# Splitting every store of a streaming row-scale kernel in two 4 MB halves, one moved ahead of the next load of `initial`, and moving the head of VectorE's loop

## The chip, the cores and the metric

The kernel runs on one core of a Trainium2 chip. The metric is the device time in microseconds (us) of one execution of the whole program, lower is better; the time before is the median of 3 runs. The profile comes from one execution of its own, whose time is given beside its span.

## What is computed

```python
def _L0_rec_ref(initial, X, alphas, bias):
    # initial, X: (16384, 2048) float32; alphas: (2048, 1); bias: (2048,)
    scale = X @ alphas
    return initial * scale + X + bias
```

Every row of X gives one number (its dot product with alphas), which scales the same row of `initial`; X and bias are added. `initial` and X are read once and the output is written once, 134.2 MB each.

## The kernel before

The 16384 rows are cut in 16 tiles of 1024 rows. In a tile each of the 128 partitions holds 8 consecutive rows, so that a whole tile is one contiguous run of 64 KB per partition in DRAM and half of it (4 rows of each partition, rows 0 to 3 or 4 to 7) one run of 32 KB. A half tile is 4 MB (the profile prints 4096.0 KB), a whole one 8 MB.

**Buffers.** X has one buffer, `x_halves`, of two halves, so a half can be loaded again as soon as the half's four rows are mixed. `initial` has two whole-tile slots, `init_tiles[:, s]` with s = n mod 2 for tile n. The result is written over `initial` in its slot and stored from there, so a slot takes the next `initial` only once its store has landed.

**VectorE (DVE).** Per half tile: four dot products of X rows with `alphas_all` (L173, each with a small read of the accumulator), two additions of the bias (L178), then four mixes `init = init * scale + x` (L191), each of which counts `mixes_done` up by one. Ahead of the dots stands a wait for the half of X (`x_loaded[h]`), ahead of the first half's mixes a wait for `initial` (`init_loaded[s]`). The loop runs over 8 passes of two tiles, and `LOOP_SLOT` (104) says at which instruction slot of VectorE's stream the head of this loop is placed. **GpSimd (POOL)** adds the bias to the other two rows of each half (L204). **PE** and **ACT** spread alphas and bias over the partitions at the start and are then done.

**SyncE (SP)** issues every large DMA, all on one queue (q1 in the profile), in an order written out by hand. `load_x` is L95, `load_init` L98, the whole-tile `store` L105, the last tile's store in three pieces (4 MB, 2 MB, 2 MB) L133, and L137 the last waits. In its loop, one turn for tile n does in this order: wait until the first half of tile n-1 is mixed; load X of tile n, half 0; wait until the store of tile n-2 has landed, whose slot is needed; load `initial` of tile n; wait until the second half of tile n-1 is mixed; load X of tile n, half 1; store tile n-1, both halves in one DMA.

Of the kernel before, what the change touches and what calls it, by code (L numbers as in the profile page):

```python
# [9 lines left out]
HALVES = 2  # L10

DVE_SHIFTS = 2
SLOTS = 2
# [1 line left out]
SPRAY = 16  # L15
PAD = 4
DMA_DONE = 16
LOOP_SLOT = 104


def rec_scale_program(nc, initial, X, alphas, bias, out):
# [9 lines left out]
    TILES = B // TILE_ROWS  # L31
    BANKS = D // BANK
    PASSES = TILES // SLOTS
    LAST = TILES - 1
# [7 lines left out]
    with ExitStack() as ctx:  # L42
        def sbuf(name, shape):
            return ctx.enter_context(nc.sbuf_tensor(name, shape, F32))

        def sem(name):
            return ctx.enter_context(nc.semaphore(name))

        x_halves = sbuf("x_halves", [PARTITIONS, HALVES, HALF_ROWS, D])
        init_tiles = sbuf("init_tiles", [PARTITIONS, SLOTS, ROWS, D])  # L50
# [17 lines left out]
        bias_ready = sem("bias_ready")  # L68
        x_loaded = [sem(f"x_loaded{h}") for h in range(HALVES)]
        init_loaded = [sem(f"init_loaded{s}") for s in range(SLOTS)]  # L70
        stored = [sem(f"stored{s}") for s in range(SLOTS)]
        last_stored = sem("last_stored")

        dotted = [[sem(f"dotted{h}_{r}") for r in range(HALF_ROWS)] for h in range(HALVES)]
# [3 lines left out]
        def tile_of(dram, n):  # L78
            return dram[bass.ds(n * TILE_ROWS, TILE_ROWS), :].rearrange("(p r) d -> p r d", p=PARTITIONS)

        def half(h):
            return slice(h * HALF_ROWS, (h + 1) * HALF_ROWS)
# [7 lines left out]
        @block.sync  # L90
        def _(sp):


            def load_x(n, h):
                sp.dma_start(x_halves[:, h], tile_of(X, n)[:, half(h)]).then_inc(x_loaded[h], DMA_DONE)  # L95

            def load_init(n, s):
                sp.dma_start(init_tiles[:, s], tile_of(initial, n)).then_inc(init_loaded[s], DMA_DONE)  # L98

            def wait_mixes(n, h):  # L100

                sp.wait_ge(mixes_done, n * ROWS + (h + 1) * HALF_ROWS)

            def store(n, s):
                sp.dma_start(tile_of(out, n), init_tiles[:, s]).then_inc(stored[s], DMA_DONE)  # L105

            load_x(0, 0)
            load_init(0, 0)
            load_x(0, 1)

            sp.wait_ge(bias_spread, BANKS)
            load_init(1, 1)
            wait_mixes(0, 0)
            load_x(1, 0)
            wait_mixes(0, 1)
            load_x(1, 1)
            store(0, 0)

            with sp.Fori(1, PASSES) as k:
                for s in range(SLOTS):  # L120
                    n = k * SLOTS + s
                    wait_mixes(k * SLOTS + (s - 1), 0)
                    load_x(n, 0)

                    sp.wait_ge(stored[s], k * DMA_DONE)
                    load_init(n, s)
                    wait_mixes(k * SLOTS + (s - 1), 1)
                    load_x(n, 1)
                    store(k * SLOTS + (s - 1), (s - 1) % SLOTS)

            for first, after in LAST_PIECES:
                sp.wait_ge(mixes_done, LAST * ROWS + after)
                sp.dma_start(tile_of(out, LAST)[:, first:after],  # L133
                             init_tiles[:, LAST % SLOTS, first:after]).then_inc(last_stored, DMA_DONE)
            for s in range(SLOTS):
                sp.wait_ge(stored[s], len(range(s, LAST, SLOTS)) * DMA_DONE)
            sp.wait_ge(last_stored, len(LAST_PIECES) * DMA_DONE)  # L137

        @block.tensor
# [12 lines left out]
        def _(dve):  # L152
# [3 lines left out]
            with nc.Fori(0, PASSES, engines=bass.OrderedEngineSet([dve.engine]),  # L156
                         head_slot={dve.engine: LOOP_SLOT}) as k:
                dve.wait_ge(alphas_spread, BANKS)
# [87 lines left out]
```

## Time and profile before

| what | value |
|---|---|
| median of 3 runs | 938.07 us (937.94 to 938.22) |
| the profiled execution's own time | 938.05 us |
| its span, first to last instruction | 936.3 us |
| VectorE busy | 793.0 us, 85% |
| GpSimd busy | 287.1 us, 31% |
| DMA queue q1 | 402.66 MB, 99.7% of 16 engines |

The span is what lies between the first and the last instruction; 1.75 us of the execution's own time lie around it. Busy shares are averages over the whole span. A DMA engine's time is that of its packets, so a share of 100% says that all 16 engines moved data all the time.

### The profile page before, as it was taken

To read this page: it belongs to the slowest core of one execution; us is meant where nothing else is said; L and a number is where in the kernel's file an instruction comes from. 1 tells how busy PE (TensorE), PEld (TensorE's weight loads), DVE (VectorE), ACT (ScalarE), POOL (GpSimd) and SP (SyncE) were. 2 spreads that over 40 slices of the span, in tenths; PEclk is the share of its full clock that TensorE was granted. 3 is DMA by queue.
4 is the path that set the end of the run, shared out by engine and by line. 5 is a ranking of instruction groups with operands and counts; after the bars stand their busy time and mean duration, and the time that the engine had idled before them with its cause. 6 is when DMAs were issued, how large, how long until landed. Compare 5 with 4: busy or idle time off the path is not lost.

```text
span 936.3 us, 980 instructions
## 1 busy us (share of the span) xinstructions
PE 14.0 (1%) x16; PEld 5.1 (1%) x16; DVE 793.0 (85%) x449; ACT 3.6 (0%) x5; POOL 287.1 (31%) x68
## 2 busy tenths in 40 slices
PE   5000000000000000000000000000000000000000
PEld 2000000000000000000000000000000000000000
DVE  2989999988897888979889798896988979889793
ACT  1000000000000000000000000000000000000000
POOL 1333333331233312333123332133321333213330
DMA  9999999999999999999999999999999999999998
GB/s 404 446 413 427 417 442 424 438 437 440 423 431 433 438 434 445 414 435 449 428 423 427 437 438 445 428 420 435 452 414 448 434 419 447 437 417 444 423 434 363
DMA packets 9539, 402.68 MB, mean 430 GB/s; under 512 B 1073, under 2 KB 1089, under 8 KB 1089
## 3 DMA queue, kind: packets, MB, share of 16 engines
q1 hardware_dynamic: 9504, 402.66, 99.7%
q10 hardware_dynamic: 34, 0.02, 0.0%
q14 instruction: 1, 0.01, 0.0%
HBM read 268.45 MB, written 134.22 MB: 430 GB/s over the span
## 4 chain that ended last, share of the span: by engine, by line
DMA 45%; DVE 40%; issue 3%; DVEq 1%; SPq 0%
DMA x_halves<-in_r_X_dram 45%; DVE products L173 16%; DVE init_tiles L191 13%; DVE x_halves L178 11%; DVEq L42 0%; DVE scales L173 0%; SPq L95 0%; DVEq L156 0%; DVEq L183 0%; DVEq L167 0%; DVEq L160 0%; DVEq L185 0%; DVEq L172 0%
## 5 line engine op out<-in xcount | busy, mean ns | idle before, releaser
L204 POOL TENSOR_TENSOR x_halves<-x_halves,bias_all 128x2048 f32<-128x2048 f32 x64 | 286.9, 4504 | 621.2 <-DVE scales L173 621.2
L173 DVE CUSTOM_DVE_ANT_0 products<-x_halves,alphas_all 128x2048 f32<-128x2048 f32 x128 | 293.9, 2296 | 79.7 <-DMA x_halves<-in_r_X_dram 59.9
L191 DVE SCALAR_TENSOR_TENSOR init_tiles<-init_tiles,scales,x_halves 128x2048 f32<-128x2048 f32 x128 | 292.4, 2346 | 48.7 <-DMA init_tiles<-in_r_initial_dram 46.5
L178 DVE TENSOR_TENSOR x_halves<-x_halves,bias_all 128x2048 f32<-128x2048 f32 x64 | 203.9, 3225 | 0.0
L173 DVE DVE_READ_ACCUMULATOR2_ANT scales<- 128x1 f32 x128 | 17.9, 140 | 0.0
L144 PE MATMUL alphas_all<-init_tiles,ones 1*128 1x512 f32 x8 | 7.2, 1072 | 2.6 <-DMA init_tiles<-in_L_rec_alphas_dram 2.6
L148 PE MATMUL products<-init_tiles,ones 1*128 1x512 f32 x8 | 7.0, 1056 | 0.0
L148 PEld LDWEIGHTS products<-init_tiles,ones 1*128 1x128 f32 x8 | 2.7, 332 | 4.2 <-issue 4.2
L144 PEld LDWEIGHTS alphas_all<-init_tiles,ones 1*128 1x128 f32 x8 | 2.5, 325 | 5.7 <-issue 5.7
L217 ACT COPY bias_all<-products 128x512 f32<-128x512 f32 x4 | 2.3, 585 | 11.7 <-PE products L148 11.7
L217 ACT ACT_TABLE_LOAD x1 | 1.3, 1283 | 1.9 <-issue 1.9
L153 DVE MEMSET ones<- 1x128 f32 x1 | 0.2, 165 | 0.8 <-PEq L233 0.8
L233 POOL MEMSET const-float32-0.0<- 128x1 f32 x1 | 0.1, 98 | 0.2 <-issue 0.2
L233 POOL MEMSET const-bfloat16-1.0<- 128x1 bf16 x1 | 0.1, 101 | 0.0
L233 POOL MEMSET const-uint8-127<- 128x1 uint8 x1 | 0.1, 101 | 0.0
L233 POOL MEMSET const-float32-1.0<- 128x1 f32 x1 | 0.1, 98 | 0.0
## 6 DMA issues: line engine op xcount, KB each, us to landing
x_halves<-in_r_X_dram SPq DMA_DIRECT2D x32, 4096.0 KB, 29.4
out_dram<-init_tiles SPq DMA_DIRECT2D x1, 4096.0 KB, 29.4
out_dram<-init_tiles SPq DMA_DIRECT2D x2, 2048.0 KB, 13.5
init_tiles<-in_r_initial_dram SPq DMA_DIRECT2D x16, 29.0
out_dram<-init_tiles SPq DMA_DIRECT2D x15, 51.7
init_tiles<-in_L_rec_alphas_dram ACTq DMA_DIRECT2D x1, 8.0 KB
init_tiles<-in_L_rec_bias_dram ACTq DMA_DIRECT2D x1, 8.0 KB, 6.8
```

The lines of the kernel that those rows point to most:

```text
L144: nc.tensor.matmul(alphas_all[:, b * BANK:(b + 1) * BANK], ones[:], alphas_row[:, b * BANK:(b + 1) * BANK], start=True, stop=True).then_in ...
L148: nc.tensor.matmul(products[:, b * BANK:(b + 1) * BANK], ones[:], bank_of_row(bias_row, b), start=True, stop=True).then_inc(bias_spread, 1)
L153: nc.vector.memset(ones[:], 1.0).then_inc(ones_ready, 1)
L173: nc.vector.tensor_tensor_reduce(out=products[:], in0=x_halves[:, h, r], in1=alphas_all[:], scale=1.0, scalar=0.0, op0=ALU.mult, op1=ALU.a ...
L178: nc.vector.tensor_tensor(x_halves[:, h, r], x_halves[:, h, r], bias_all[:], ALU.add).then_inc(shifted[h][r], 1)
L191: nc.vector.scalar_tensor_tensor(out=row, in0=row, scalar=scales[:, h, r:r + 1], in1=x_halves[:, h, r], op0=ALU.mult, op1=ALU.add).then_in ...
L204: nc.gpsimd.tensor_tensor(x_halves[:, h, r], x_halves[:, h, r], bias_all[:], ALU.add).then_inc(shifted[h][r], 1)
L217: nc.scalar.copy(bias_all[:, b * BANK:(b + 1) * BANK], products[:, b * BANK:(b + 1) * BANK]).then_inc(bias_ready, 1)
L233: nc = _bacc.Bacc("TRN2", target_bir_lowering=False, num_devices=1)
```

## The change

Each tile's store becomes two DMAs of 4 MB (runs of 32 KB per partition where there were runs of 64 KB), each with its own semaphore per slot. In the loop, half 0 of tile n-1 is stored right behind the load of X of tile n, half 0, that is ahead of the wait for the slot and of the load of `initial` of tile n; half 1 is stored where the whole store stood, behind X of tile n, half 1. The wait for a slot now waits for both halves of the store of tile n-2. The loop is one pass shorter, and the last two tiles (14 and 15) are written out: there both halves of the store stand behind X half 1, as the whole store did. The last tile's three pieces are as before. The head of VectorE's loop is placed at instruction 128 instead of 104; VectorE's instructions are the same.

```diff
-LOOP_SLOT = 104
+LOOP_SLOT = 128
...
-        stored = [sem(f"stored{s}") for s in range(SLOTS)]
+        stored = [[sem(f"stored{s}_{h}") for h in range(HALVES)] for s in range(SLOTS)]
...
-            def store(n, s):
-                sp.dma_start(tile_of(out, n), init_tiles[:, s]).then_inc(stored[s], DMA_DONE)
+            def store_half(n, s, h):
+                sp.dma_start(tile_of(out, n)[:, half(h)],
+                             init_tiles[:, s, half(h)]).then_inc(stored[s][h], DMA_DONE)
...
             wait_mixes(0, 0)
             load_x(1, 0)
+            store_half(0, 0, 0)
             wait_mixes(0, 1)
             load_x(1, 1)
-            store(0, 0)
-
-            with sp.Fori(1, PASSES) as k:
+            store_half(0, 0, 1)
+
+            def wait_slot(k, s):
+
+                for h in range(HALVES):
+                    sp.wait_ge(stored[s][h], k * DMA_DONE)
+
+            with sp.Fori(1, PASSES - 1) as k:
                 for s in range(SLOTS):
                     n = k * SLOTS + s
-                    wait_mixes(k * SLOTS + (s - 1), 0)
+                    before = k * SLOTS + (s - 1)
+                    wait_mixes(before, 0)
                     load_x(n, 0)
-
-                    sp.wait_ge(stored[s], k * DMA_DONE)
+                    store_half(before, (s - 1) % SLOTS, 0)
+                    wait_slot(k, s)
                     load_init(n, s)
-                    wait_mixes(k * SLOTS + (s - 1), 1)
+                    wait_mixes(before, 1)
                     load_x(n, 1)
-                    store(k * SLOTS + (s - 1), (s - 1) % SLOTS)
+                    store_half(before, (s - 1) % SLOTS, 1)
+
+            for n in range(TILES - SLOTS, TILES):
+                s = n % SLOTS
+                wait_mixes(n - 1, 0)
+                load_x(n, 0)
+                wait_slot(n // SLOTS, s)
+                load_init(n, s)
+                wait_mixes(n - 1, 1)
+                load_x(n, 1)
+                for h in range(HALVES):
+                    store_half(n - 1, (n - 1) % SLOTS, h)
...
             for s in range(SLOTS):
-                sp.wait_ge(stored[s], len(range(s, LAST, SLOTS)) * DMA_DONE)
+                for h in range(HALVES):
+                    sp.wait_ge(stored[s][h], len(range(s, LAST, SLOTS)) * DMA_DONE)
```

## Rows read from the trace of the kernel before

**Rows 1.** The page: busy time, DMA share by slice, GB/s, the queue.
```profile
PE 14.0 (1%) x16; PEld 5.1 (1%) x16; DVE 793.0 (85%) x449; ACT 3.6 (0%) x5; POOL 287.1 (31%) x68
...
DMA  9999999999999999999999999999999999999998
...
q1 hardware_dynamic: 9504, 402.66, 99.7%
```

**Rows 2.** Timeline of SP's DMA issues in the steady part: start, us taken.
```profile
806.20 0.33 SPq L95 DMA_DIRECT2D x_halves<-in_r_X_dram  x1
...
838.74 0.33 SPq L95 DMA_DIRECT2D x_halves<-in_r_X_dram  x1
...
858.43 0.33 SPq L98 DMA_DIRECT2D init_tiles<-in_r_initial_dram  x1
...
864.26 0.33 SPq L95 DMA_DIRECT2D x_halves<-in_r_X_dram  x1
864.69 0.38 SPq L105 DMA_DIRECT2D out_dram<-init_tiles  x1
```

**Rows 3.** Timeline of VectorE, same stretch; in brackets its idle time and what ended it.
```profile
839.10 2.30 DVE L173 CUSTOM_DVE_ANT_0 products<-x_halves,alphas_all 128x2048 f32<-128x2048 f32 x1 [0.55 <-DMA x_halves<-in_r_X_dram]
...
868.11 2.30 DVE L173 CUSTOM_DVE_ANT_0 products<-x_halves,alphas_all 128x2048 f32<-128x2048 f32 x1 [4.01 <-DMA x_halves<-in_r_X_dram]
...
887.56 9.14 DVE L191 SCALAR_TENSOR_TENSOR init_tiles<-init_tiles,scales,x_halves 128x2048 f32<-128x2048 f32 x4 [3.70 <-DMA init_tiles<-in_r_initial_dram]
896.72 25.80 SPq L133 DMA_DIRECT2D out_dram<-init_tiles  x3
897.16 2.30 DVE L173 CUSTOM_DVE_ANT_0 products<-x_halves,alphas_all 128x2048 f32<-128x2048 f32 x1 [0.47 <-DMA x_halves<-in_r_X_dram]
```

**Rows 4.** The page's DMA issues: count, KB each, median us from issue to landing.
```profile
out_dram<-init_tiles SPq DMA_DIRECT2D x15, 51.7
```

**Rows 5.** Waits of VectorE: total us, times, longest us.
```profile
DVE products L173 <- DMA x_halves<-in_r_X_dram: 59.9, 27, 4.1
DVE init_tiles L191 <- DMA init_tiles<-in_r_initial_dram: 46.5, 13, 3.7
```

**Rows 6.** Waits of SP's queue.
```profile
SPq L98 <- DMA out_dram<-init_tiles: 249.9, 14, 19.9
...
SPq L137 <- DMA out_dram<-init_tiles: 13.3, 1, 13.3
```

**Rows 7.** Timeline of the start.
```profile
0.75 0.51 ACTq L212 DMA_DIRECT2D init_tiles<-in_L_rec_alphas_dram  x1
...
2.62 7.16 PE L144 MATMUL alphas_all<-init_tiles,ones 1*128 1x512 f32 x8 [2.62 <-DMA init_tiles<-in_L_rec_alphas_dram]
...
42.77 2.29 DVE L173 CUSTOM_DVE_ANT_0 products<-x_halves,alphas_all 128x2048 f32<-128x2048 f32 x1 [0.18 <-DMA x_halves<-in_r_X_dram]
...
71.84 2.29 DVE L173 CUSTOM_DVE_ANT_0 products<-x_halves,alphas_all 128x2048 f32<-128x2048 f32 x1 [4.08 <-DMA x_halves<-in_r_X_dram]
...
97.00 0.34 SPq L95 DMA_DIRECT2D x_halves<-in_r_X_dram  x1
...
112.58 9.14 DVE L191 SCALAR_TENSOR_TENSOR init_tiles<-init_tiles,scales,x_halves 128x2048 f32<-128x2048 f32 x4
121.64 2.29 DVE L173 CUSTOM_DVE_ANT_0 products<-x_halves,alphas_all 128x2048 f32<-128x2048 f32 x1
```

**Rows 8.** Chain of waits, the piece that ends at the fourth tile's second half.
```profile
171.78 28.54 DMA x_halves<-in_r_X_dram
```

**Rows 9.** Queue q1 in windows 859:867, 870:886, 899:915: packets, MB, share.
```profile
q1 hardware_dynamic: 107, 3.64, 105.2%
...
q1 hardware_dynamic: 124, 6.46, 93.3%
...
q1 hardware_dynamic: 123, 6.46, 93.1%
```

**Rows 10.** A window at the end: last columns PEclk, DMA share, GB/s.
```profile
930.00:935.00 5.00, 0.00 (x0) 0.00 (x0) 0.00 (x0) 0.00 (x0) 0.00 (x0) 1.00 0.57 242
```

## The prediction

> **What bounds the kernel now.** I read the page first. It shows no compute engine at its limit (VectorE, the busiest, 85%) but DMA slices that stand at 9 nearly to the last, and a queue q1 whose packets fill 99.7% of 16 engines [rows 1]. So the question is whether the DMA engines ever run dry, and at what rate they run. Next I read SP's issues beside VectorE's starts, to see in which order the DMAs land [rows 2, 3]. VectorE's starts at 839.10, 868.11, 887.56 and 897.16 each end a wait for a DMA, so each is a landing. The reader is to see that the landings come in the order of issue, each one transfer's time after the last: `initial` (8 MB) 887.56 - 868.11 = 19.45 us after the X half ahead of it, the next X half (4 MB) 897.16 - 887.56 = 9.60 us after that, and the whole store at 864.69 + 51.7 = 916.4, that is 19.3 us after that [rows 2 to 4]. The stretch from 839.10 to 868.11, 29.01 us, holds a store and an X half, so that X half took 29.01 - 19.3 = 9.7 us. One tile is 9.7 + 19.45 + 9.6 + 19.3 = 58.06 us for 25.17 MB, 433 GB/s, and 897.16 - 839.10 = 58.06. VectorE works 793.0 / 16 = 49.6 us per tile and waits for the rest: 4.01 + 3.70 + 0.47 = 8.2 us [rows 1, 3, 5]. SP's queue waits 249.9 us for stores [rows 6], which costs nothing while something is still queued.
>
> Is it ever empty? In the steady part X half 0 is issued at 838.74, behind a store that lands at 839.10 + 19.3 = 858.4, and `initial` at 858.43, just as that store lands, with X half 0 (9.7 us) still ahead of it [rows 2, 3]. The smallest backlog there is 9.7 us. In the first pass the backlog is smaller: after X of tile 1, half 0, lands at 71.84, a 4 MB load and an 8 MB store are queued (29.0 us, to 100.9 at the steady rate), and the next issue comes at 97.00, 3.9 us before that [rows 7]. So it never empties.
>
> The end: the last piece is issued about 0.33 us before 896.72 + 25.80 = 922.52 and SP waits 13.3 us for it, to 935.5 [rows 3, 6]. 2 MB take 4.84 us at 433 GB/s, so some 8.5 us of work stood ahead of it and VectorE's last mixes are not late.
>
> **The change, part by part.**
>
> *Order.* In the loop the queue now holds X half 0, store half 0, `initial`, X half 1, store half 1. The bytes are the same, 402.66 MB. I follow it with 9.68 us per 4 MB (58.06 / 6) and VectorE's own times: four mixes 9.15 us, and 25 us from the start on a half to its last mix, 96.8 - 71.84 in the row at 71.84 and the issue that follows at 97.00 [rows 3, 7]. Count from the landing of `initial` n at 0. Mixes of half 0 end at 9.2, so X half 0 and store half 0 are issued there. Meanwhile X half 1 lands at 9.7 and store half 1 of tile n-1 at 19.4. That ends the wait for the slot, and `initial` n+1 is issued, with X half 0 and store half 0 ahead of it: a backlog of 19.4 us where it was 9.7. X half 0 lands at 29.0, store half 0 at 38.7, `initial` n+1 at 58.1. VectorE starts half 1 at 9.7 and ends it at 34.7, when X half 1 and store half 1 are issued, long before 58.1. It then has X half 0 already, works 16 us (four dots, two bias additions: the 25 less the 9.15), ends at 50.6 and waits 7.5 us for `initial`. The smallest backlog is 19.4 - 9.2 = 10.2 us. The period stays six times 9.68, 58.06. Cost 0, hidden by that backlog; if the cover were gone, each us of a late issue past 10.2 would cost one us per tile.
>
> The waits move. SP's wait for stores shrinks from 19.9 to about 10.2 per tile, and nothing is gained, since what waits behind it on SP's queue (`initial`) is a place in a line that is not empty. Behind that wait stand only the wait for mixes and X half 1, due at 34.7; the wait ends at 19.4. Store half 0's own issue costs SP some 0.4 us (0.33 to 0.38 each [rows 2]) ahead of that wait, 9.4 us before the wait ends: nothing.
>
> *First pass.* After 71.84: store half 0 of tile 0 (81.5), X (91.2), store half 1 (100.9). VectorE needs that X at 96.8. The next issue comes at 97.00 as before, 3.9 us before the queue would end. `initial` 2 is issued at 100.9 but goes behind store half 0 of tile 1, and lands at 100.9 + 38.7 = 139.6 instead of 132; VectorE, busy with its bias additions until 137.6 (121.64 + 16), waits 2 us there, with 19 us still queued. Cost 0.
>
> *The last two tiles.* Their order is that of before, so the end is too: after the last X lands there follow 8 MB of store 14 and 8 MB in three pieces, 38.7 us, while VectorE needs 25 and the last 2 MB 4.84: 8.9 us to spare. The unrolled code costs SP a few issues of 0.33 us, none of them late. Cost 0.
>
> *Smaller runs, 15 more DMAs.* This is the one part that touches the rate. The trace has both sizes. By landings, two X halves take 9.7 + 9.6 = 19.3 us, the 64 KB runs of `initial` 19.45 and of the store 19.3 (51.7 is a median, so 0.1 either way). Halves against wholes: -0.15 to +0.1 per tile, and 15 such stores give -2.2 to +1.5 us. By the packets' own time, the window in the X half (8 us long) shows 16 x 8 x 1.052 / 3.64 = 37.0 engine-us per MB, that in the store (16 us long) 16 x 16 x 0.931 / 6.46 = 36.9, that in `initial` 36.97 [rows 9]. So 0.1 x 8.39 / 16 = 0.05 us per tile, 0.8 us in 15, about what rounding allows. I take +0.5 us: the packets' reading, drawn a little toward the landings, whose middle is below zero.
>
> A fixed price per DMA can't show here: an X half pays it twice as often as `initial` per byte and is no slower. The Trainium skill, in DMA: Bandwidth & Descriptors, "Anatomy of one DMA", gives each DMA of its (GpSimd-issued) path about 2 us of fixed setup and completion, which speaks against splitting; 15 more in series would be 30 us. The trace agrees with such a time only for a DMA alone, and shows none of it behind a backlog.
>
> *Turns between reading and writing.* A tile's queue turned from loads to stores and back once; it now does so twice, 26 more turns in all over 13 tiles. From below: from 42.77 to 71.84 the queue held only loads, 12.58 MB in 29.07 us, while the mixed tile has 58.06 / 2 = 29.03 for the same bytes [rows 7, 3]. So turns cost 0 or less. From above: the X half behind a store took 9.7, that behind a load 9.6, 0.1 us per turn back, 1.3 us in 13. I take 0, by the load-only stretch, which has no median in it.
>
> *VectorE's loop at 128.* No instruction is added. The back edge shows now no pause: mixes from 112.58 for 9.14 us, the next pass's first dot at 121.64 [rows 7]. A pause would lie in 7.5 us of waiting per tile, 15 per pass. Value 0; from below it can give nothing, since VectorE is not late anywhere; above, see the rivals.
>
> Sum: 936.3 + 1.75 around it + 0.5 = 938.55 against its own 938.05, whose run stands 0.02 under the median of 938.07. Forecast 938.6 us.
>
> **Rivals.**
>
> *A, forecast: one saturated queue, only the order changes.* 938.6; own range 937.2 to 939.9.
>
> *B, slower: turns cost.* Each added return from store to load costs 0.1 us (above), with the packets' 0.8: 938.07 + 1.3 + 0.8 = 940.2. It decides beyond 0.2% (1.9 us, about what this kernel's measurement tells from no change) once a turn costs over 0.08 us. For it: the 9.7 against 9.6. Against it: the load-only stretch.
>
> *C, slower: VectorE late in the first pass.* The margin is 3.9 us. If placing the loop at 128 gave VectorE a pause of, say, 8.5 us between 71.84 and 97.00, the queue would stand empty for 4.6 us: 943. It decides from a pause of 5.3 us, and would have to fall in the one pass where 7.5 us of waiting don't yet stand by. The Trainium skill, in Runtime: NRT & Kernel Launch, "Instruction fetch mechanics", says that a taken branch to a target outside the fetched window stalls the engine; the back edge at 121.64 shows no such stall, so I give this little.
>
> *D, faster: the losses around the steady part shrink.* From 71.84 to the landing at 171.78 + 28.54 = 200.32 there are 13 units of 4 MB, 125.8 us, but 128.5 went by: 2.7 us lost, once, near the first stores [rows 7, 8]. At the end the share falls to 0.57 in 930 to 935: some engines are done 2 us before the last [rows 10]. If the new order avoids the first loss: 938.05 + 0.5 - 2.7 = 935.85, 935.9. For it: the loss stands where the order changes. Against: an empty queue did not cause it, and nothing says that this order avoids it. The same page of the Trainium skill puts the ceiling of the DMA fabric at 435 GB/s ("Where 436 GB/s comes from"); 433 here agrees, so that a higher rate is not among my cases.
>
> *E: 15 more DMAs are paid in full.* The first small load is issued at 0.75 and PE starts on it at 2.62, 1.9 us [rows 7]; 15 times that is 28 us, 966. Against it: the X halves.
>
> **How the numbers follow.** A 0.74, B 0.13, C 0.02, D 0.08, E 0.01, something unnamed 0.02. The time is A's. The range reaches from D's edge to B: 936.4 to 940.4, which leaves out half of D, C, E and a little of B. Faster by over 0.2% (below 936.2): half of D and the low tail of A, 0.08. Slower by over 0.2% (above 939.9): B, C, E and the high tail of A, 0.17. The same: 0.75.
>
> **What the profile of the changed kernel would show.** Right: q1 at 99.7% or so, the steady tile 58.06 to 58.15; SP's wait for stores about 141 us instead of 249.9 (3.9 for tile 2, 12 x 10 for tiles 3 to 14, 17.5 for tile 15 behind two store halves); VectorE's wait for `initial` up from 46.5 to about 90 and that for X down from 59.9 to about 13; store half 0 landing 29 us after issue, half 1 42, `initial` 38.7. Wrong: a steady tile over 58.2 (B, or the runs' size), an empty slice near 100 (C), tiles equal but a landing earlier by 200 us (D). The prediction falls if the DMA rate depends on which kind of transfer stands next to which.

## The result, and the profile after

| | before | changed |
|---|---|---|
| median | 938.07 us (937.94 to 938.68, 9 runs) | 940.49 us (939.68 to 941.40, 9 runs) |
| ratio | | 1.0023, 95% interval 1.0015 to 1.0031 |
| span of the profiled execution | 936.3 us | 938.7 us |
| its own time | 938.05 us | 940.49 us |

The change costs 0.23%, 2.2 us by the ratio and 2.4 by the medians. The forecast gave "the same within 0.2%" the most weight; the interval, 0.15% to 0.31%, lies on both sides of that line. By the ratio the time is 1.0023 x 938.07 = 940.2, just inside the top of the forecast's range; the median itself, 940.49, is 0.1 us above it. The changed kernel's runs scatter over 1.7 us, those of before over 0.7 here (over 1.2 to 1.4 in the larger samples of the experiments).

Of the page after, the lines that answer to [rows 1, 4]: busy time, the DMA share, the queue, and the DMA issues (count, KB each, median us from issue to landing).

```profile
PE 14.0 (1%) x16; PEld 5.1 (1%) x16; DVE 792.1 (84%) x449; ACT 3.6 (0%) x5; POOL 287.2 (31%) x68
...
DMA  9999999999999999999999999999999999999998
...
q1 hardware_dynamic: 11664, 402.66, 99.6%
...
x_halves<-in_r_X_dram SPq DMA_DIRECT2D x32, 4096.0 KB, 26.8
out_dram<-init_tiles SPq DMA_DIRECT2D x31, 4096.0 KB, 39.3
...
init_tiles<-in_r_initial_dram SPq DMA_DIRECT2D x16, 38.6
```

The waits after, of VectorE and of SP's queue (total us, times, longest), against [rows 5, 6]:

```profile
DVE init_tiles L212 <- DMA init_tiles<-in_r_initial_dram: 94.7, 13, 7.9
...
DVE products L194 <- DMA x_halves<-in_r_X_dram: 14.7, 15, 5.5
```

```profile
SPq L125 <- DMA out_dram<-init_tiles: 128.8, 14, 17.4
```

The reader is to see that all the waits moved as the new order says they must, and that the page shows little else: the engines are as busy, the queue as full to 0.1%. The lost time can't be read from a wait's sum. It shows when landings are laid side by side. VectorE's starts that end a wait for a DMA, after:

```profile
73.45 2.30 DVE L194 CUSTOM_DVE_ANT_0 products<-x_halves,alphas_all 128x2048 f32<-128x2048 f32 x1 [5.53 <-DMA x_halves<-in_r_X_dram]
...
144.02 9.14 DVE L212 SCALAR_TENSOR_TENSOR init_tiles<-init_tiles,scales,x_halves 128x2048 f32<-128x2048 f32 x4 [5.01 <-DMA init_tiles<-in_r_initial_dram]
...
202.32 9.14 DVE L212 SCALAR_TENSOR_TENSOR init_tiles<-init_tiles,scales,x_halves 128x2048 f32<-128x2048 f32 x4 [7.95 <-DMA init_tiles<-in_r_initial_dram]
...
783.47 9.14 DVE L212 SCALAR_TENSOR_TENSOR init_tiles<-init_tiles,scales,x_halves 128x2048 f32<-128x2048 f32 x4 [7.81 <-DMA init_tiles<-in_r_initial_dram]
...
899.57 2.29 DVE L194 CUSTOM_DVE_ANT_0 products<-x_halves,alphas_all 128x2048 f32<-128x2048 f32 x1 [0.46 <-DMA x_halves<-in_r_X_dram]
```

X of tile 1, half 0, lands at 73.45 where it landed at 71.84 [rows 7]: 1.6 us late. At 202.32 as many bytes have moved (20 transfers of 4 MB) as before at 200.32 [rows 8]: 2.0 us late. From there to the last X, at 899.57 against 897.16 [rows 3], another 0.4. The steady tile is (783.47 - 202.32) / 10 = 58.12 us where it was 58.06. So in this execution most of the loss lies in the first 200 us, and all but 0.2 us of that ahead of 144.02, since 202.32 - 144.02 = 58.30.

Windows of 6 us in this stretch, first of the kernel after, then of the kernel before. The last three columns are TensorE's clock (no part of this), the DMA share and GB/s. Packets are counted whole, so shares over 1 appear, and share and GB/s swing together from one window to the next. What tells slow packets is GB/s divided by the share: the rate of an engine while it works. It is 433 or so in the steady part.

```profile
66.00:72.00 6.00, 0.00 (x0) 0.00 (x0) 1.92 (x1) 0.00 (x0) 0.00 (x0) 1.00 1.00 350
72.00:78.00 6.00, 0.00 (x0) 0.00 (x0) 4.51 (x3) 0.00 (x0) 2.11 (x1) 1.00 1.01 437
78.00:84.00 6.00, 0.00 (x0) 0.00 (x0) 5.93 (x7) 0.00 (x0) 6.00 (x2) 1.00 1.00 431
...
96.00:102.00 6.00, 0.00 (x0) 0.00 (x0) 5.97 (x5) 0.00 (x0) 1.22 (x1) 1.00 1.05 426
102.00:108.00 6.00, 0.00 (x0) 0.00 (x0) 5.93 (x7) 0.00 (x0) 6.00 (x2) 1.00 0.94 399
108.00:114.00 6.00, 0.00 (x0) 0.00 (x0) 6.00 (x2) 0.00 (x0) 1.75 (x1) 1.00 0.99 377
```

```profile
66.00:72.00 6.00, 0.00 (x0) 0.00 (x0) 1.92 (x2) 0.00 (x0) 0.00 (x0) 1.00 1.01 426
72.00:78.00 6.00, 0.00 (x0) 0.00 (x0) 5.93 (x5) 0.00 (x0) 3.73 (x1) 1.00 1.11 426
78.00:84.00 6.00, 0.00 (x0) 0.00 (x0) 5.97 (x5) 0.00 (x0) 5.24 (x2) 1.00 1.02 410
...
96.00:102.00 6.00, 0.00 (x0) 0.00 (x0) 5.93 (x6) 0.00 (x0) 2.84 (x1) 1.00 0.86 371
102.00:108.00 6.00, 0.00 (x0) 0.00 (x0) 5.97 (x5) 0.00 (x0) 6.00 (x2) 1.00 1.01 437
108.00:114.00 6.00, 0.00 (x0) 0.00 (x0) 5.90 (x3) 0.00 (x0) 0.13 (x1) 1.00 1.06 459
```

A share of 1.00 with 350 GB/s says that the engines were busy all the time, but that their packets took longer. It is a slow stretch, not a dry queue. The kernel after has one at 66 to 72, just ahead of its first store (store half 0 of tile 0 stands behind the X half that lands at 73.45). It has another at 96 to 114, strongest at 108 to 114 (377 / 0.99 = 381), where X of tile 2, half 0, is read and store half 0 of tile 1 comes next. The kernel before has one, spread over 72 to 84 (426 / 1.11 = 384 and 410 / 1.02 = 402) and about as large, ahead of its first store too, then none at 96 to 114 (431 to 433).

### The profile page after: what moved, and what is told of

Same layout as the page of the kernel before. It is cut to its first block, busy times and chain, and to the rows that moved or that the text cites. A ratio compares the mean times of both kernels' runs of the same rounds, so it can differ in the third digit from the quotient of the medians.

```text
span 938.7 us, 1008 instructions
## 1 busy us (share of the span) xinstructions
PE 14.0 (1%) x16; PEld 5.1 (1%) x16; DVE 792.1 (84%) x449; ACT 3.6 (0%) x5; POOL 287.2 (31%) x68
## 3 DMA queue, kind: packets, MB, share of 16 engines
q1 hardware_dynamic: 11664, 402.66, 99.6%
## 4 chain that ended last, share of the span: by engine, by line
DMA 45%; DVE 39%; issue 5%; DVEq 1%; SPq 0%
DMA x_halves<-in_r_X_dram 45%; DVE products L194 16%; DVE init_tiles L212 12%; DVE x_halves L199 11%; DVEq L42 0%; DVE scales L194 0%; SPq L96 0%; DVEq L177 0%; DVEq L204 0%; DVEq L188 0%; DVEq L181 0%; DVEq L206 0%; DVEq L193 0%
## 5 line engine op out<-in xcount | busy, mean ns | idle before, releaser
L212 DVE SCALAR_TENSOR_TENSOR init_tiles<-init_tiles,scales,x_halves 128x2048 f32<-128x2048 f32 x128 | 292.4, 2347 | 96.8 <-DMA init_tiles<-in_r_initial_dram 94.7
## 6 DMA issues: line engine op xcount, KB each, us to landing
init_tiles<-in_r_initial_dram SPq DMA_DIRECT2D x16, 38.6
```

Source lines behind the costliest of these rows:

```text
L212: nc.vector.scalar_tensor_tensor(out=row, in0=row, scalar=scales[:, h, r:r + 1], in1=x_halves[:, h, r], op0=ALU.mult, op1=ALU.add).then_in ...
```

## The experiments

Three theories were to be told apart. **Slot:** the place of VectorE's loop costs. **Size:** the 32 KB runs, or the 15 DMAs more, cost. **Turns:** a turn of the queue from loads to a store costs, either at every turn or at the first ones only. All kernels but slot128 have VectorE's loop at 104. All kernels ran for 5 rounds beside the kernel before. "Early X" is VectorE's start on X of tile 1, half 0; "last X" its start on the last half. Before: 71.84 and 897.16. These two are from one profiled execution each.

| kernel | median us | ratio | 95% interval | early X | last X |
|---|---|---|---|---|---|
| slot128 | 938.27 | 1.0002 | 0.9993 to 1.0011 | 71.70 | 897.23 |
| order104 | 940.14 | 1.0022 | 1.0012 to 1.0031 | 73.89 | 901.36 |
| split_behind | 939.25 | 1.0012 | 1.0003 to 1.0021 | 71.89 | 898.45 |
| order_late | 940.64 | 1.0028 | 1.0018 to 1.0038 | 72.07 | 900.13 |
| early_only | 940.12 | 1.0022 | 1.0012 to 1.0031 | 73.31 | 898.98 |
| first_store_early | 939.10 | 1.0007 | 0.9998 to 1.0016 | 73.17 | 898.21 |
| runs32 | 939.28 | 1.0010 | 1.0001 to 1.0019 | 71.90 | 898.55 |
| contiguous_halves | 939.38 | 1.0012 | 1.0003 to 1.0021 | 72.13 | 898.47 |
| quarters_apart | 942.76 | 1.0051 | 1.0038 to 1.0064 | 73.31 | 900.53 |
| quarters_mixed_late | 942.10 | 1.0046 | 1.0033 to 1.0060 | 73.35 | 900.86 |
| quarters_mixed | 947.34 | 1.0095 | 1.0081 to 1.0110 | 78.94 | 906.70 |
| split_partitions | 1177.80 | 1.255 (medians) | | 71.58 | |

**slot128.** The kernel before with one constant changed.

```diff
-LOOP_SLOT = 104
+LOOP_SLOT = 128
```

> The kernel before with VectorE's loop at 128 and nothing else. If the placing of the loop costs: ratio to before up to 1.0023. If it is hidden (as VectorE's idle time per tile says, the same in both profiles to 0.1 us): 1.0000, within 0.0005.

1.0002, no change. **order104** is the complement: the changed kernel with the constant back at 104.

```diff
-LOOP_SLOT = 128
+LOOP_SLOT = 104
```

> The changed kernel with VectorE's loop back at 104, so that only the stores differ from before. If the loop's place has no part in it: ratio 1.0015 to 1.0031, like the whole change. If it is the loop's place: 1.000.

1.0022, the whole loss. The place of the loop has no part in it that these runs can tell. (Its profiled execution, 942.27 us, is the slowest of its 11; its landings are later than typical.)

**split_behind.** The stores in halves, both where the whole store stood.

```diff
             load_x(1, 0)
-            store_half(0, 0, 0)
             wait_mixes(0, 1)
             load_x(1, 1)
+            store_half(0, 0, 0)
             store_half(0, 0, 1)
...
                     load_x(n, 0)
-                    store_half(before, (s - 1) % SLOTS, 0)
                     wait_slot(k, s)
...
                     load_x(n, 1)
-                    store_half(before, (s - 1) % SLOTS, 1)
+                    for h in range(HALVES):
+                        store_half(before, (s - 1) % SLOTS, h)
```

> Stores in two halves of 32 KB runs, but both halves stay behind X half 1, loop at 104: the size alone. By the packets (0.04 us per tile, 0.6 us in all) 1.0006, if the order makes the rest of the loss. If smaller runs and 15 more DMAs make all of it: 1.0023. If the loss near the start is chance that any kernel with another start meets: somewhere between, and its runs spread over 1.5 us as those of the changed kernel do.

1.0012, half of the loss, 1.1 us, with the early X on time. It is between the two cases that I had named. Halving the stores alone costs something; the value is twice what the forecast took, but the interval (0.3 to 2.0 us) holds the forecast's 0.5.

**runs32.** As many DMAs as before in the same order, but a pad between the halves of each slot on the chip, so that `initial` and the stores move in 32 KB runs.

```diff
-        init_tiles = sbuf("init_tiles", [PARTITIONS, SLOTS, ROWS, D])
+        init_padded = sbuf("init_padded", [PARTITIONS, SLOTS, HALVES, HALF_ROWS * D + GAP])
```

> The kernel before, same 66 large DMAs in the same order, but a pad of 64 bytes between the halves of a slot in the on-chip buffer, so that initial and the stores move in runs of 32 KB. If the shorter runs cost what split_behind lost (1.0012 with 15 stores): 1.0015 to 1.0025, as 31 transfers are affected. If it is the number of DMAs: 1.0000 to 1.0005.

1.0010, between the 1.0015 of the one case and the 1.0005 of the other: it is slower with not one DMA more, though its interval begins at 1.0001. So the run length costs by itself, about 0.9 us in 31 transfers of 8 MB. That split_behind lost as much in 15 says either that the number of DMAs has some part too, or that the two differ by scatter; the intervals overlap, and nothing here tells which.

**contiguous_halves.** Rows assigned so that half a tile is 4 MB in one piece in DRAM; all runs 32 KB.

```diff
-            return dram[bass.ds(n * TILE_ROWS, TILE_ROWS), :].rearrange("(p r) d -> p r d", p=PARTITIONS)
+            return dram[bass.ds(n * TILE_ROWS, TILE_ROWS), :].rearrange("(h p r) d -> p h r d", h=HALVES, p=PARTITIONS)
```

> The kernel before with another assignment of rows: partition p holds 4 rows of the first 512 and 4 of the second 512 of each tile, so that half a tile is one contiguous 4 MB in DRAM and all runs are 32 KB. If the slow X packets near 70 to 80 us come from reading 32 KB runs at a pitch of 64 KB: they go, and it gains about 1 us on runs32 (perhaps 0.9995 against before). If not: like runs32.

1.0012, like runs32. The slow stretch is still there (437 GB/s at a share of 1.05, then 355 at 0.91, in 72 to 78 and 78 to 84), so the pitch of the X reads isn't what makes it. This was to beat the kernel before and did not.

**order_late.** Old order for the stores of tiles 0 to 2, the new one from tile 3 on; halves throughout. `old_turn(n)` is the turn of split_behind.

```diff
...
+            for n in range(SLOTS, 2 * SLOTS):
+                old_turn(n)
...
-            with sp.Fori(1, PASSES - 1) as k:
+            with sp.Fori(2, PASSES - 1) as k:
```

> The changed order of stores only from tile 3's store on; the stores of tiles 0, 1 and 2 in halves, but both behind X half 1, loop at 104. If the 2.0 us are lost by the order of the first three stores: 1.0006, the X half of tile 3 lands at 200.3 to 200.6, and the rest is the size. If turns cost at any time: 1.0018 or more, and the steady tile is above 58.15 us.

A miss for the expectation that the start is all there is beside the size: the early X is on time (72.07), X of tile 3, half 1, lands at 200.25 as expected, and yet it is at 1.0028. Both signs that I had named for "turns cost at any time" came: 1.0018 or more, and a steady tile above 58.15 us, (900.13 - 200.25) / 12 = 58.32. **early_only** is its complement, the new order for the stores of tiles 0 to 2 only.

```diff
+            for n in range(SLOTS, 2 * SLOTS):
...
+                load_x(n, 0)
+                store_half(n - 1, (s - 1) % SLOTS, 0)
...
+                load_x(n, 1)
+                store_half(n - 1, (s - 1) % SLOTS, 1)
...
-            with sp.Fori(1, PASSES - 1) as k:
+            with sp.Fori(2, PASSES - 1) as k:
...
                     load_x(n, 0)
-                    store_half(before, (s - 1) % SLOTS, 0)
                     wait_slot(k, s)
...
                     load_x(n, 1)
-                    store_half(before, (s - 1) % SLOTS, 1)
+                    for h in range(HALVES):
+                        store_half(before, (s - 1) % SLOTS, h)
```

> The complement of order_late: the new order for the stores of tiles 0, 1 and 2 only, then both halves behind X half 1; loop at 104. Theory T (a turn from loads to stores slows the loads just ahead of it, most of all the first turns, when the 16 engines run in step): X of tile 1, half 0, lands at 73.4 to 73.9 instead of 71.9, and the ratio is 1.0020 or more. Theory S (only the number of turns in the steady part counts): it lands at 71.9, ratio 1.0012 as split_behind. If the order has no part and the rest is scatter: 1.0012 too, but with the late landing at 73.4.

1.0022 and 73.31, as theory T had it: undoing the new order from tile 4 on, in 10 of the loop's 12 turns, gives nothing back. order_late and early_only contradict each other if effects add: above split_behind they have 1.6 and 1.0 thousandths, which would make 2.6 where the whole order adds 1.0. More on this below.

**first_store_early.** The kernel before, with only the first of its 15 loop stores cut and moved; every other transfer is as it was.

```diff
             load_x(1, 0)
+            store_first(0)
             wait_mixes(0, 1)
             load_x(1, 1)
-            store(0, 0)
+            store_first(1)
```

> The kernel before with one edit: tile 0's store is cut in halves, the first ahead of X of tile 1, half 1. All later stores are whole and stand as before; loop at 104. Theory T1 (the first turns to a store slow the loads ahead of them, and an early first store adds such a turn): X of tile 1, half 0, lands at 73.3 to 73.9 instead of 71.8, ratio 1.0010 to 1.0015. Theory R (all of the loss is the 32 KB runs of 15 stores): 1.0000.

The early X is late (73.17), as T1 has it, and the ratio is 1.0007: under the 1.0010 expected, and its interval touches 1. Six windows of it:

```profile
66.00:72.00 6.00, 0.00 (x0) 0.00 (x0) 1.59 (x1) 0.00 (x0) 0.00 (x0) 1.00 1.00 350
72.00:78.00 6.00, 0.00 (x0) 0.00 (x0) 4.76 (x5) 0.00 (x0) 2.39 (x1) 1.00 1.01 437
78.00:84.00 6.00, 0.00 (x0) 0.00 (x0) 5.97 (x5) 0.00 (x0) 6.00 (x2) 1.00 1.01 437
...
108.00:114.00 6.00, 0.00 (x0) 0.00 (x0) 5.90 (x3) 0.00 (x0) 1.47 (x1) 1.00 1.11 481
...
132.00:138.00 6.00, 0.00 (x0) 0.00 (x0) 6.00 (x4) 0.00 (x0) 2.38 (x1) 1.00 0.99 399
138.00:144.00 6.00, 0.00 (x0) 0.00 (x0) 5.80 (x4) 0.00 (x0) 0.00 (x0) 1.00 1.07 437
```

And four windows of split_behind, whose first store stands one X half, some 10 us, further back:

```profile
66.00:72.00 6.00, 0.00 (x0) 0.00 (x0) 1.93 (x2) 0.00 (x0) 0.00 (x0) 1.00 1.01 431
72.00:78.00 6.00, 0.00 (x0) 0.00 (x0) 5.93 (x5) 0.00 (x0) 3.68 (x1) 1.00 1.14 437
78.00:84.00 6.00, 0.00 (x0) 0.00 (x0) 5.97 (x5) 0.00 (x0) 5.29 (x2) 1.00 0.86 344
...
108.00:114.00 6.00, 0.00 (x0) 0.00 (x0) 5.90 (x3) 0.00 (x0) 0.18 (x1) 1.00 1.05 453
```

The slow stretch is in both, at 66 to 72 in the one (350 at a share of 1.00) and at 72 to 84 in the other (437 / 1.14 = 383, 344 / 0.86 = 400). It stands ahead of the first store, wherever that store stands. first_store_early has a second one as well, at 132 to 144 (399 / 0.99 = 403, 437 / 1.07 = 408), about where X of tile 2, half 1, is read, ahead of the whole store of tile 1. Where the store of tile 1 is also cut and moved ahead, the second stands earlier, at 108 to 114. It is in the kernel after (381) and stronger in order104:

```profile
108.00:114.00 6.00, 0.00 (x0) 0.00 (x0) 6.00 (x4) 0.00 (x0) 2.19 (x1) 1.00 0.98 350
```

**quarters_apart, quarters_mixed, quarters_mixed_late.** The changed order with every X load and store in 2 MB pieces; X and store pieces apart, alternating, or alternating from tile 4 on. The first half of the loop's turn, from quarters_apart to quarters_mixed:

```diff
                     load_xq(n, 0, 0)
-                    load_xq(n, 0, 1)
                     store_q(before, (s - 1) % SLOTS, 0, 0)
+                    load_xq(n, 0, 1)
                     store_q(before, (s - 1) % SLOTS, 0, 1)
```

> The changed order with every X load and store in 2 MB pieces of 16 KB runs: two X pieces, two store pieces, initial, two X pieces, two store pieces. As many turns as the changed kernel, 60 DMAs more. If the number of DMAs or the size of runs costs: well above 1.0022, some 1.005. If turns cost: 1.002 to 1.003.

> The same 2 MB pieces, but X and store pieces alternate: twice as many turns as quarters_apart, nothing else changed. Theory T: slower than quarters_apart by 0.001 or more of the ratio, with the early X landing later still. If turns are free: equal to quarters_apart within 0.0005.

1.0051 and 1.0095. That looks like a high price of turns, but four windows of quarters_mixed show another thing:

```profile
98.00:100.00 2.00, 0.00 (x0) 0.00 (x0) 2.00 (x2) 0.00 (x0) 0.00 (x0) 1.00 1.01 434
100.00:102.00 2.00, 0.00 (x0) 0.00 (x0) 2.00 (x2) 0.00 (x0) 0.00 (x0) 1.00 0.25 107
102.00:104.00 2.00, 0.00 (x0) 0.00 (x0) 2.00 (x2) 0.00 (x0) 0.00 (x0) 1.00 0.04 16
104.00:106.00 2.00, 0.00 (x0) 0.00 (x0) 2.00 (x1) 0.00 (x0) 0.00 (x0) 1.00 0.55 131
```

Here the queue is dry (share 0.04): X of tile 1, half 0, lands at 78.94, behind a store piece, VectorE's 25 us start that much later, and the next issue comes at 104.12, after the queue has ended. It is rival C's event, a queue that runs dry in the first pass, but brought about by a late X and not by a pause of VectorE: (1 - 0.25) x 2 + (1 - 0.04) x 2 + (1 - 0.55) x 2 = 4.3 us, against 4.6 us between the two medians. quarters_mixed_late avoids it:

```diff
+            for n in range(SLOTS, 2 * SLOTS):
...
+                load_x(n, 0)
+                store_half(n - 1, (n - 1) % SLOTS, 0)
...
-            with sp.Fori(1, PASSES - 1) as k:
+            with sp.Fori(2, PASSES - 1) as k:
```

> 2 MB pieces, started as in quarters_apart, with X and store pieces alternating only from tile 4 on, where the queue never runs dry. If turns in the steady part are free: 1.0051 as quarters_apart, and all of the 1.0095 of quarters_mixed was the dry queue near 102 us and the slow packets near it. If turns cost: 1.0075 or more.

1.0046, not above quarters_apart. In 10 tiles of the steady part the queue returns from store to load 20 times more, which at rival B's 0.1 us would be 2 us, a ratio of 1.0072. These turns cost nothing that five runs of each can tell, some 1 us in all.

**split_partitions.** Halves cut by partitions (64 and 64), runs of 64 KB, both behind X half 1.

```diff
+                part = slice(h * (PARTITIONS // 2), (h + 1) * (PARTITIONS // 2))
+                sp.dma_start(tile_of(out, n)[part],
+                             init_tiles[part, s]).then_inc(stored[s][h], DMA_DONE)
```

> Stores in two 4 MB halves behind X half 1 as in split_behind, but cut by partitions (64 and 64) with the runs left at 64 KB. If the 1.0012 of split_behind come from the shorter runs: 1.0000 to 1.0004. If from 15 more DMAs: 1.0012. If a store from 64 partitions doesn't keep the 16 engines at the pace: slower than 1.005, its packets over 2.42 us.

1177.8 us, with six runs from 1153 to 1190: it falls under its third case, and says nothing on runs against DMAs; runs32 was made in its place. Two of its landings, between which lie a store and an X half:

```profile
160.10 2.29 DVE L195 CUSTOM_DVE_ANT_0 products<-x_halves,alphas_all 128x2048 f32<-128x2048 f32 x1 [1.06 <-DMA x_halves<-in_r_X_dram]
207.79 2.30 DVE L195 CUSTOM_DVE_ANT_0 products<-x_halves,alphas_all 128x2048 f32<-128x2048 f32 x1 [22.69 <-DMA x_halves<-in_r_X_dram]
```

207.79 - 160.10 - 9.7 = 38.0 us for a store that took 19.3. This is one store; over all 15 the profiled execution is (1164.2 - 936.3) / 15 = 15.2 us longer per store, an average of some 34.5 us.

## Where the forecast held and where it failed, point by point

The forecast, 938.6, was 1.6 us too low by the ratio and 1.9 by the median. That its range reached as far as 940.2 is owed to rival B, whose mechanism is not the one found.

**Bound, waits, backlog: held.** One saturated queue with landings in the order of issue gave 141 us for SP's wait for stores (128.8 measured, so 9% too much), about 90 for `initial` (94.7), 13 for X (14.7), 38.7 from issue to landing of `initial` (38.6), a steady tile of 58.06 to 58.15 (58.12). The last two tiles cost nothing: from the last X's landing to the end of the span 938.7 - 899.57 = 39.1 us, before 936.3 - 897.16 = 39.1.

**VectorE's loop at 128, cost 0: held** (slot128, order104). Rival C did not occur in the changed kernel; SP's issue of X of tile 2 at 98.62 still met a queue that was busy (share 0.94 or more after it).

**Smaller runs, +0.5: low, but inside the interval.** By split_behind it is +0.0012, 1.1 us (0.3 to 2.0). If the middle value is right, the step that drew the value toward the landings was the weak one: their spread of 0.15 us per transfer hid a cost of 0.07 (1.1 / 15), and the packets' reading, 0.8, was nearer. runs32 and contiguous_halves show that the run length is part of it without one DMA more. The Trainium skill, in DMA: Bandwidth & Descriptors, "Anatomy of one DMA", states about 2 us per DMA for its GpSimd-issued path. By that, 15 more DMAs in series would have been an estimated 30 us; here, behind a full queue, they cost 1.1 us with the shorter runs included.

**Turns, cost 0 by the load-only stretch: failed for the first tiles.** That stretch, 42.77 to 71.84, ends one X half ahead of the first store, and in the kernel before the slow stretch had hardly begun by then (426 / 1.01 = 422 in 66 to 72). It bounds the rate of loads, not the price of the first turns. A sign of that price was in the rows I read as rival D: 2.7 us lost between 71.84 and 200.32, "once, near the first stores". I had asked if the new order would avoid it, never if it would add to it. It does. With the first store moved ahead, the early X is late in all six kernels that do so without alternating pieces at the start (73.17 to 73.89), and in none of the seven kernels whose first store stays behind (71.58 to 72.13). The forecast of the first pass had `initial` of tile 2 land at 139.6; VectorE starts on it at 144.02. The prediction's last sentence named what it would fall by, a DMA rate that depends on which kinds of transfer stand side by side, and in the first tiles this is what the windows look like.

Laying a price on it, with (1 - rate / 433) x share x 6 us per window, the rate being GB/s over the share: the kernel after loses 1.15 us at 66 to 72, and 0.4, 0.1 and 0.7 at 96 to 114, 2.4 in all; the kernel before loses 0.8 and 0.4 at 72 to 84, 1.2 in all. So the kernel before pays one such loss and the changed one two. By the same windows, each of the six kernels with an early first store has a second stretch (0.8 us in first_store_early, 1.1 to 1.7 in the others), and the kernel before, split_behind, order_late and runs32 lose 0.1 us or less at 96 to 114. The time of the first edit alone, first_store_early, is +0.6 us (-0.2 to +1.5).

**Sum as measured.** Size 1.1 and order 0.9 (order104 less split_behind) make order104's 2.0. Of the order's 0.9, early_only has all, 0.9; first_store_early has 0.6 of it. The 0.9 is a difference of medians whose own intervals overlap (1.0012 to 1.0031 and 1.0003 to 1.0021). What carries it is that the early landings and the second slow stretch, of about that size, come and go with the first store's place.

**Rival B** named 940.2, which is what came (1.0023 x 938.07 = 940.2), but by another mechanism: 0.1 us at each of 13 returns from store to load. quarters_mixed_late against quarters_apart (1.0046 to 1.0051) shows turns in the steady part free within the intervals; order_late, below, is the run that speaks for B. That a rival's number comes out does not make its mechanism true.

**Rival D** did not occur: the loss near the first stores was not avoided. The ceiling of 435 GB/s that it ascribes to "the same page" is in the Trainium skill's DMA: Bandwidth & Descriptors, "Where 436 GB/s comes from"; the steady rates here, 431 to 433 GB/s, stay under it.

**What stays open.** order_late is slower than split_behind by 0.0016 though only its order from tile 3 on differs, while early_only and the quarters say that this order is free. In the profile, its last X lands 900.13 - 200.25 = 699.9 us after X of tile 3, half 1, in split_behind 898.45 - 199.97 = 698.5, in the changed kernel (from 202.32, same bytes) 697.25. The page's line for the queue, of order_late and then of split_behind:

```profile
q1 hardware_dynamic: 11664, 402.66, 99.4%
```

```profile
q1 hardware_dynamic: 11664, 402.66, 99.6%
```

99.4% of 939.6 is 934.0 us of packets per engine, 99.6% of 937.6 is 933.8: the same within the rounding (0.5 us either way). So the 2.0 us between the two spans are for the most part not packets that took longer, as in the slow stretches, but time in which engines had no packet. For the kernel before and the changed one the same sum gives 933.5 and 934.9, so there roughly 1.4 of the 2.4 us are in the packets. Windows at the end of order_late (span 939.6) show where engines are without work, and below them those of the kernel before (936.3):

```profile
932.00:934.00 2.00, 0.00 (x0) 0.00 (x0) 0.00 (x0) 0.00 (x0) 0.00 (x0) 1.00 0.37 156
934.00:936.00 2.00, 0.00 (x0) 0.00 (x0) 0.00 (x0) 0.00 (x0) 0.00 (x0) 1.00 0.21 90
936.00:938.00 2.00, 0.00 (x0) 0.00 (x0) 0.00 (x0) 0.00 (x0) 0.00 (x0) 1.00 0.06 25
```

```profile
932.00:934.00 2.00, 0.00 (x0) 0.00 (x0) 0.00 (x0) 0.00 (x0) 0.00 (x0) 1.00 0.39 164
934.00:936.00 2.00, 0.00 (x0) 0.00 (x0) 0.00 (x0) 0.00 (x0) 0.00 (x0) 1.00 0.06 25
```

At 932 to 934 most of the 16 engines are done in both. A share of 0.06 is one engine of 16; in the kernel before the last one works in 934 to 936, in order_late in 936 to 938, 2 us longer. The last wait ends only after it, so one laggard sets the end. How far it falls behind differs from run to run (this kernel's runs lie between 939.6 and 942.8) and is not settled: neither which engine it is, nor why it loses, nor whether order_late's order has a part in it. So that the steady part's turns are free is likely, not shown.

Nor is it shown why the first turns slow the loads, or why a first store moved ahead brings a second slow stretch. The windows account for 1.2 of the 2.7 us that the kernel before loses between 71.84 and 200.32; the rest is open. The pitch is excluded (contiguous_halves), as is an empty queue. Landings and windows are from one execution of each kernel.

No kernel here was faster than the one before.

## What to carry to other kernels

This kernel's queue was full all the time, and reordering it could then win nothing by filling gaps; what was left was the price per byte and the price of an order's own disturbances. Take the price per byte from the packets' time in long windows rather than from single landings. A loss that the trace shows once, at a known event, may be the price of that event: before moving or multiplying such events, ask what stood there. Keep transfers as long as the buffers allow, and compare landings at equal bytes rather than totals of waits to find a loss that no wait shows. In short windows, divide GB/s by the share before calling one slow.

## What the runs showed of the hardware

A store from 64 partitions ran at half the rate: 8.39 MB in 38.0 us, 221 GB/s against 435. The Trainium skill, in SBUF — State Buffer, "Door 1: The DMA port swizzle", says that the bandwidth depends on how many of 16 ports the partitions reach, and that partition bit 6 picks the port of a pair, so that 64 partitions in a row reach 8; the trace of this one store agrees, with half the rate within 2%; the average over all 15, some 34.5 us, is 243 GB/s, a little over half.

Runs of 32 KB are a little slower than runs of 64 KB even at 8 MB per DMA: 0.9 us over 31 transfers (runs32, 0.1 to 1.8). With X and stores in 16 KB runs and some 60 DMAs more, quarters_apart lost 2.7 us more than order104 (1.0051 against 1.0022).
